# A decoder layer with a top-2 mixture of experts: earlier float16 routing, residual added in the expert results, a written-out program with another order of the batch steps

## Chip, cores and metric

One NeuronCore of a Trainium2 chip runs the whole layer in one launch. The metric is the device time in microseconds. TensorE is called PE, VectorE DVE, ScalarE ACT, GpSimd POOL, and SP is the engine that only issues DMAs.

## What is computed

x and a context have 16 batches of 128 tokens with 256 features. Three sublayers, each followed by a layer norm of the sum with its input:

```
x = layernorm(x + attn(x))        # linear attention: softmax of q over features, of k over tokens
x = layernorm(x + xattn(x, ctx))  # 16 heads of 16 features, softmax over 128 context tokens
g = gelu(x @ wg1 + bg1); probs = softmax(g @ wg2)      # 8 experts
gates = probs where among the 2 highest, else 0
h = gelu(x @ w_in[e]); o = h @ w_out[e]                # 256 -> 512 -> 256
x = layernorm(x + sum_e gates[e] * o[e])
```

## The kernel before

**Batch pipeline.** The two attention sublayers are cut into steps of one batch (128 tokens on 128 partitions). Each engine has its own order of steps, written as words `step/lag`: in turn i of the pipeline the step works on batch i minus lag. The first eight turns and the last six are written out, the others run in a hardware loop of two turns. Names of buffers that come in pairs alternate with the batch. The steps of PE in short: xcT turns x and the context, qv, kk and kv2 are projections (each as three float16 products), qk turns the softmaxes, st, oT and ao are the linear attention and its output, x1T and q2 the second query, nat computes scores once for their row maxima (mx on DVE, turned in mT), sc computes them again with the maxima subtracted, ex on ACT is the exponential (L638), pv the sums, ao2 the output, x2T turns the result, gh is the hidden layer of the router. The `through(...)` lines of PE are waits that free a PSUM bank; `B_...`, `NAT_BANK` and `SC_BANK` say which bank a step uses. SP loads x and the context, stores each finished batch twice into `x2d` in HBM (the rows of first and second choice), and in turns 4 and on loads a piece of expert weights (`weights`), which ACT and DVE split into a high and a low float16 half (`ewh`, `ewl`); 12 of the 16 pieces are done in the pipeline, four behind it, since the exponentials use the place of the last two experts.

**Routing.** Behind the pipeline PE computes the logits of all 16 batches (`gate_logits`), DVE the softmax and both choices with 128 columns at a time, PE counts with `before` and `ones` how many tokens of each expert come ahead of each token, and DVE works out for every choice its slot: a column of 128 places (`column`) and the place in it (`place_in`). Tiles have 256 slots, there are `MAXT` = 23 of them with 46 columns of 128 in use. `HOT` (one-hot over places), `HOTC` (one-hot over columns) and `COLS` (that times the row number and times the gate) are float32 and written for four batches at once; 32 matmuls HOT x COLS give `home`, the HBM row of each slot, and `gate`, its weight.

**Expert tiles.** POOL gathers the rows of a tile with two indirect DMAs (`gather`, L510, four buffers TX) and scatters the results with two more (`put`, L519). PE turns tile t+2 (`tile_turn`, L1331), projects tile t+1 up and tile t down, in this order in each turn; each projection is 24 matmuls of 256 columns. ACT and DVE split the turned tile into float16 halves, ACT does the gelu into `HF` (L687), DVE casts it to `HH` (L988) and subtracts for `HL` (L990), ACT multiplies the result by the gate into `Y` (`gated`, L699). Four tiles are one turn of a hardware loop. `gather(t+4)` waits for the transposes of tile t, and stands ahead of `put(t)` in POOL's order.

**Tail.** SP has loaded x2 back into `rows_all` during the routing, and loads both results (`parts`) of four batches at a time. POOL adds the first, DVE the second and the statistics, POOL raises to the power -1/2, ACT normalizes, SP stores.

Of the kernel before, what the change touches and what calls it, by code (L numbers as in the profile page):

```python
# [42 lines left out]
GT = 4  # L43
# [4 lines left out]
TR = 4  # L48
MAXI = -(-MAXT // TR)
MAXC = MAXI * TR * HALVES  # L50
SPARE = MAXC * P
MAGIC = 1.5 * 2 ** 23
# [10 lines left out]
def decoder_layer(nc, x, ctx, wpack, rows, vecs, wg1, bg1, wg2, w_in, w_out, out):  # L63
    x2d = nc.dram_tensor("x2d", (2 * NB * S + SPARE, D), f32).ap()
    parts = nc.dram_tensor("parts", (2 * NB * S + SPARE, D), f32).ap()
    es = ExitStack()
    with es:
# [6 lines left out]
        def sem(name):  # L74
# [60 lines left out]
        EX = [EW[:, 6 + p, :, :].rearrange("q l n -> q (l n)").bitcast(f32)  # L135
              .rearrange("q (u j t) -> q u j t", u=4, j=4) for p in range(2)]
# [7 lines left out]

        x_v = x.rearrange("(i p) s d -> i p s d", p=2)
        ctx_v = ctx.rearrange("(i p) s d -> i p s d", p=2)
        rows_v = rows_all[:].rearrange("q (i p) d -> q i p d", p=2)
        spare_v = x2d[2 * NB * S:2 * NB * S + SPARE].rearrange("(i p f s) d -> i p s f d", p=2, f=MAXC // NB, s=S)
        x2d_v = [x2d[k * NB * S:(k + 1) * NB * S].rearrange("(i p s) d -> i p s d", p=2, s=S) for k in range(2)]
# [7 lines left out]
        lmax = sb("lmax", [P, NB])  # L157
# [3 lines left out]
        PR = sb("PR", [P, NB, NE])  # L161
# [4 lines left out]
        along = sb("along", [P, P])  # L166
        spare_i = sb("spare_i", [P, MAXC], mybir.dt.int32)
# [6 lines left out]
        top = sb("top", [P, 2, NB])  # L174
        rest = sb("rest", [P, NB, NE])
# [4 lines left out]
        counts = sb("counts", [P, NE])  # L180
        over = sb("over", [P, NE, NB])
# [4 lines left out]
        SL = sb("SL", [P, NB, NE])  # L186
        spick = sb("spick", [P, 2, NB, NE])
        slot_f = sb("slot_f", [P, 2, NB])
        column = sb("column", [P, 2, NB])
        place_in = sb("place_in", [P, 2, NB])  # L190
        shift = sb("shift", [P, 2, NB])
# [3 lines left out]
        passed = sb("passed", [P, MAXI * TR, NE])  # L195
        texp_f = sb("texp_f", [P, MAXI * TR])
        texp = sb("texp", [P, MAXI * TR], mybir.dt.int32)
# [5 lines left out]
        TX = [sb(f"TX{k}", [P, HALVES, D]) for k in range(TR)]  # L203
# [7 lines left out]
        HOT = [weights[:, 2048 * k:2048 * k + 2048].rearrange("p (b t) -> p b t", b=NB) for k in range(2)]  # L211
        COLS = rows_all[:].rearrange("p b d -> p (b d)")[:, 0:2 * NB * 2 * MAXC]\
            .rearrange("p (k b v c) -> p k b v c", k=2, b=NB, v=2)
        HOTC = scratch[:, 0:2 * NB * MAXC].rearrange("p (k b c) -> p k b c", k=2, b=NB)
        gate_v = gate[:].rearrange("q (i k f) -> q i k f", k=TR, f=HALVES)
        texp_v = texp[0:1, :].rearrange("q (i k) -> q i k", k=TR)
# [46 lines left out]
        s_gg, s_l_ps, s_lsb = sem("s_gg"), sem("s_l_ps"), sem("s_lsb")  # L263
        s_gh, s_gcp = sem("s_gh"), sem("s_gcp")
        s_ewld = [sem(f"s_ewld{q}") for q in range(2)]
        s_cnt_sel = sem("s_cnt_sel")
        s_spare, s_cnt_ps, s_slot = sem("s_spare"), sem("s_cnt_ps"), sem("s_slot")
        s_x2ld = sem("s_x2ld")
        s_hot, s_cols, s_tab_ps, s_table = sem("s_hot"), sem("s_cols"), sem("s_tab_ps"), sem("s_table")
        s_tld = [[sem(f"s_tld{k}{f}") for f in range(HALVES)] for k in range(TR)]  # L270
# [9 lines left out]
        s_fs0, s_fnm = sem("s_fs0"), sem("s_fnm")  # L280
# [16 lines left out]
        def within(t):  # L297

            return not isinstance(t, int) or t < MAXT

        def pipeline(eng, order, emit):
# [4 lines left out]
            def iteration(half, odd, live):  # L306
                for step, lag in steps:
                    if lag in live:
                        at = odd - lag
                        emit(step, 2 * half + at, at % 2, half + at // 2)  # L310

            def peeled(i):
                iteration(i // 2, i % 2, [lag for lag in range(last + 1) if 0 <= i - lag < NB])
            for i in range(8):
                peeled(i)
            with eng.Fori(4, NB // 2) as half:
                for odd in range(2):
                    iteration(half, odd, range(last + 1))
            for i in range(NB, NB + last):
                peeled(i)  # L320
# [5 lines left out]
        def _(sp):  # L326
# [19 lines left out]

            def expert_part(e, p, piece):

                sp.wait_ge(s_ewl, piece - 1)
                sp.dma_start(EWF[p].rearrange("p (k n) -> p k n", k=(KC, HC)[p]), (w_in, w_out)[p][e])\  # L350
                  .then_inc(s_ewld[p], 16)

            def emit(step, b, p, half):
# [4 lines left out]
                if step == "weights" and past(b, 4):  # L358
                    if past(b, 6):
                        sp.wait_ge(s_ewl, b - 5)  # L360
                    else:
                        sp.wait_ge(s_wsp_l, KC * 3)
# [36 lines left out]
        def _(pool):  # L399
# [104 lines left out]
            def gather(t):  # L504

                if t >= TR:
                    pool.wait_ge(s_tT, t - TR + 1)
# [917 lines left out]
```

## Time and profile before

| | us |
|---|---|
| median of 3 runs | 479.18 |
| lowest, highest | 477.68, 480.66 |
| the profiled execution | 477.68 |
| its span, first to last instruction | 475.9 |
| PE, DVE, ACT, POOL busy | 378.0, 300.8, 220.3, 261.6 |

An engine counts as busy while an instruction of it runs, waits and the issue of DMAs not counted. The chain that ended last is followed back from the last instruction through what released each; 71% of it is PE.

### The profile page before, as it was taken

How to read it: one execution, taken by the hardware profiler on the slowest of the kernel's cores; microseconds unless marked ns; L12 is line 12 of the kernel's file. 1: busy time of each engine (PE TensorE's matmuls, PEld its weight loads, DVE VectorE, ACT ScalarE, POOL GpSimd, SP SyncE). 2: the span in 40 equal slices, each digit the busy share in tenths (PEclk: the TensorE clock that was granted, in tenths of full speed). 3: DMA queues.
4: the chain of work that ended last, by engine and by line, in shares of the span. 5: the costliest groups of instructions: out<-in, count | busy, mean ns of one | idle time of the engine just before them, and what ended most of it. 6: DMA issues, size and time to landing. Idle time of an engine off the chain costs nothing.

```text
span 475.9 us, 12660 instructions
## 1 busy us (share of the span) xinstructions
PE 378.0 (79%) x4153; PEld 310.2 (65%) x4154; DVE 300.8 (63%) x731; ACT 220.3 (46%) x527; POOL 261.6 (55%) x312
## 2 busy tenths in 40 slices
PE   3687999999999999999967272699999999997000
PEld 1566777777777777777646262488889898996000
DVE  2658788888888888888620695265555555553092
ACT  2234766666666666665535100344444444443015
POOL 7244466565666666666441004427777777753392
PEclk9999999999999999999985557599999999999555
DMA  7113111334332233411134004702232322221653
GB/s 254 54 46 106 25 38 43 112 123 125 123 120 68 71 105 121 154 55 59 56 112 143 0 2 132 244 25 90 93 95 88 95 93 90 97 66 56 226 192 133
DMA packets 33045, 46.83 MB, mean 98 GB/s; under 512 B 3953, under 2 KB 27121, under 8 KB 33009
## 3 DMA queue, kind: packets, MB, share of 16 engines
q1 hardware_dynamic: 28592, 34.29, 22.3%
q0 software_dynamic: 4416, 12.06, 7.9%
q8 instruction: 22, 0.36, 0.3%
q14 instruction: 15, 0.11, 0.1%
HBM read 27.73 MB, written 18.61 MB: 97 GB/s over the span
## 4 chain that ended last, share of the span: by engine, by line
PE 71%; DVE 13%; ACT 5%; DMA 4%; issue 3%; POOL 2%; SPq 0%; ACTq 0%; POOLq 0%; DVEq 0%
PE bank L294 24%; PE bank L1360 12%; PE bank L1051 11%; PE bank L1056 4%; PE bank L1265 3%; PE bank L1250 3%; PE bank L1269 3%; PE bank L1331 2%; ACT EW L638 2%; PE bank L1165 2%; PE bank L1150 2%; PE bank L1071 1%; PE bank L1167 1%; DMA scratch<-w_out 1%; DVE fst L1019 1%
## 5 line engine op out<-in xcount | busy, mean ns | idle before, releaser
L510 POOL DMA_INDIRECT TX<-x2d,home x46 | 53.4, 1162 | 52.2 <-issue 51.0
L294 PE MATMUL bank<-QS,EW 128*128 128x256 f16 x368 | 66.2, 278 | 0.7 <-DVE XB L979 0.7
L519 POOL DMA_INDIRECT parts<-QKT,home x46 | 45.6, 991 | 38.0 <-ACT QKT L699 27.0
L446 POOL TENSOR_TENSOR rstd<-veps,neghalf 128x1 f32<-128x1 f32 x48 | 37.4, 779 | 41.3 <-DVE veps L773 41.1
L1360 PE MATMUL bank<-EW,QV 128*128 x368 | 55.2, 273 | 0.6 <-DVE R L990 0.4
L294 PE MATMUL bank<-XB,EW 128*128 128x256 f16 x184 | 51.2, 278 | 0.0
L988 DVE CAST QV<-scratch 128x512 f16<-128x512 f32 x46 | 22.7, 494 | 39.8 <-ACT scratch L687 39.8
L687 ACT ACTIVATE scratch<-bank 128x512 f32<-128x512 f32 x46 | 25.0, 595 | 41.2 <-PE bank L294 41.2
L453 POOL TENSOR_SCALAR X<-R,mv,rstd 128x256 f32<-128x256 f32 x32 | 39.8, 1245 | 5.7 <-POOL rstd L446 5.7
L869 DVE TENSOR_REDUCE NM<-bank 128x4 bf16<-128x512 f32 x64 | 39.6, 681 | 2.5 <-issue 1.3
L294 PEld LDWEIGHTS bank<-QS,EW 128*128 x368 | 36.7, 100 | 5.8 <-issue 1.1
L1360 PEld LDWEIGHTS bank<-EW,QV 128*128 128x128 f16 x368 | 35.7, 98 | 5.6 <-issue 1.4
L638 ACT ACTIVATE EW<-bank 128x512 f32<-128x512 f32 x64 | 33.0, 602 | 10.6 <-PE bank L1250 10.6
L699 ACT ACTIVATE QKT<-bank,gate 128x256 f32<-128x256 f32 x46 | 19.3, 470 | 38.0 <-PE bank L1360 38.0
L1360 PE MATMUL bank<-EW,R 128*128 x184 | 35.1, 273 | 0.0
L294 PE MATMUL bank<-XCTh,weights 128*128 128x128 f16 x256 | 27.5, 222 | 8.0 <-ACT EW L638 8.0
L294 PE MATMUL bank<-weights,XCTh 128*128 128x512 f16 (+1 forms) x128 | 32.2, 341 | 1.6 <-DVE XCTl L779 1.6
L990 DVE TENSOR_TENSOR R<-scratch,QV 128x512 f16<-128x512 f32 x46 | 32.3, 702 | 1.6
L979 DVE TENSOR_TENSOR XB<-bank,QS 128x512 f16<-128x512 f32 x23 | 15.9, 691 | 23.6 <-ACT QS L565 23.5
L294 PEld LDWEIGHTS bank<-XCTh,weights 128*128 128x128 f16 x256 | 21.1, 99 | 10.8 <-ACT EW L638 10.4
L466 POOL TENSOR_TENSOR QE<-QE,qrec 128x256 f32<-128x256 f32 x16 | 9.9, 622 | 33.0 <-DVE qrec L817 33.0
L1331 PE MATMUL bank<-ident,TX 128*128 128x128 f32 x92 | 14.7, 287 | 12.9 <-DVE EW L972 12.6
(197 smaller groups left out, 948.6 us busy)
## 6 DMA issues: line engine op xcount, KB each, us to landing
x2d<-blank SPq DMA_DIRECT2D x16, 384.0 KB, 4.0
scratch<-w_in SPq DMA_DIRECT2D x8, 512.0 KB, 3.8
scratch<-w_out SPq DMA_DIRECT2D x8, 512.0 KB, 3.8
x2d<-X SPq DMA_DIRECT2D x32, 128.0 KB, 3.5
EW<-parts SPq DMA_DIRECT2D x8, 512.0 KB, 7.6
XC<-x SPq DMA_DIRECT2D x16, 128.0 KB, 3.0
XC<-ctx SPq DMA_DIRECT2D x16, 128.0 KB, 2.8
rows_all<-x2d SPq DMA_DIRECT2D x4, 512.0 KB, 8.5
```

The lines of the kernel that those rows point to most:

```text
L294: last = pe.matmul(dst, a(c), b(c), start=(c == 0 and i == 0), stop=(c == n - 1 and i == 2))
L446: pool.tensor_tensor(rstd[n][p][:], veps[n][p][:], neghalf[:, 0:1], ALU.pow).then_inc(s_rs[n], 1)
L453: pool.tensor_scalar(dst, src, mv[n][p][:, 0:1], rstd[n][p][:], ALU.subtract, ALU.mult).then_inc(signal, 1)
L510: pool.indirect_dma_start(TX[t % TR][:, f, :], None, x2d, bass.IndirectOffsetOnAxis(ap=home[:, HALVES * t + f:HALVES * t + f + 1], axis=0))\
L519: pool.indirect_dma_start(parts, bass.IndirectOffsetOnAxis(ap=home[:, HALVES * t + f:HALVES * t + f + 1], axis=0), Y[t % 2][:, f, :], None ...
L638: act.activation(EX[p][:, u, :, :], chunks(bank[SC_BANK[u]], 4), ACT.Exp, scale=DH ** -0.5)\
L687: act.activation(HF[k % 2][:, 2 * g:2 * g + 2, :], bank[2 * (k % 2) + g][:, :].rearrange("p (h t) -> p h t", h=2), ACT.Gelu, scale=1.0 / W ...
L869: dve.tensor_reduce(NM[p][:, u, 0:4], chunks(bank[NAT_BANK[u]], 4), AX.X, ALU.max, negate=True).then_inc(s_mx, 1)
L990: dve.tensor_tensor(HL[k % 2][:, part, :], HF[k % 2][:, part, :], HH[k % 2][:, part, :], ALU.subtract)\
L1051: last = pe.matmul(dst, a(c), b(c), start=(c == 0), stop=(c == KC - 1))
L1331: last = pe.transpose(bank[6 + k % 2][:, c * TW + f * P:c * TW + (f + 1) * P], TX[k][:, f, c * P:(c + 1) * P], ident[:])
L1360: last = pe.matmul(bank[4 + k % 2][:, f * D:(f + 1) * D], a[k % 2][:, h, f * P:(f + 1) * P], b[:, h, :], start=(h == 0 and i == 0 and f == 0),
```

## The change

- Pipeline: new orders and lags on all engines, other PSUM banks and waits of PE, everything written out, no hardware loop. `x1b` writes to four buffers (halves of TX) instead of `rows_all`, and the exponentials to `rows_all`, so that all 16 pieces of expert weights pass through the pipeline, from turn 2 on.
- Router: logits, choices, counts and ranks of the first 12 batches (`EARLY`) run within the last turns of the pipeline, ahead of the last x2T, those of the last four behind it. The choices are taken from the logits, the probabilities come later and only for the gates.
- HOT, COLS and the new COLG are float16 and written one batch and one choice at a time with per-partition scalars. COLS holds the row number, COLG the gate in two float16 parts. `home` and `gate` come from two sets of 32 matmuls each; PE does the second ahead of the first `tile_turn`.
- The stored rows are half of x2 (the norm gets 4 times the variance), and DVE adds the gathered row to gate times result in `gated`. So both results hold half of the residual, and x2 is not loaded back. The gelu of the router and of the experts has its scale doubled.
- Expert tiles: ACT does the gelu twice from PSUM, into HF and HH. `gather(t+4)` comes behind `put(t)` and waits for `Y` of tile t.
- Tail: groups of two batches, results loaded on SP's and ACT's queues, additions alternating between DVE and POOL.

```diff
-GT = 4
+GT = 2
+EARLY = 12
...
-        COLS = rows_all[:].rearrange("p b d -> p (b d)")[:, 0:2 * NB * 2 * MAXC]\
+        COLS = weights[:, 2048:2048 + NB * MAXC].bitcast(f16).rearrange("p (k b c) -> p k b c", k=2, b=NB)
+        COLG = rows_all[:].rearrange("p b d -> p (b d)")[:, 0:2 * NB * MAXC].bitcast(f16)\
...
-        B_XC, B_QV, B_KK, B_QK, B_ST, B_O, B_S0, B_AO, B_X1, B_KV = 4, 0, 7, 0, 1, 3, 4, 6, 3, 2
-        B_Q2, B_Q2B, B_MT, B_PV, B_AO2, B_X2, B_GH, B_BO2 = 5, 0, 5, 7, 1, 0, 6, 5
-        NAT_BANK, SC_BANK = (0, 7, 6, 5), (2, 1, 4, 3)
+        B_XC, B_QV, B_KK, B_QK, B_ST, B_O, B_S0, B_AO, B_X1, B_KV = 3, 3, 4, 7, 5, 0, 5, 0, 1, 1
+        B_Q2, B_Q2B, B_MT, B_PV, B_AO2, B_X2, B_GH, B_BO2, B_FOLD = 2, 6, 7, 2, 5, 6, 3, 6, 2
+        NAT_BANK, SC_BANK = (5, 4, 0, 6), (1, 3, 4, 7)
...
+            for i in range(NB + last):
                 for step, lag in steps:
...
-            pipeline(pool, "pw0/2 qn/1 n1/2 xb/0 x1b/2 n2/5 nr/4 qs/0", emit)
+            pipeline("qs/1 nr/5 pw0/2 x1b/3 qn/1 n2/6 xb/0 n1/2", emit)
...
-                if t >= TR:
-                    pool.wait_ge(s_tT, t - TR + 1)
+                if t >= NX:
+                    pool.wait_ge(s_y, 2 * (t - NX) + 2)
...
-                pool.wait_ge(s_y, 2 * t + 2)
                 for f in range(HALVES):
+                    pool.wait_ge(s_y, 2 * t + f + 1)
...
             for t in range(MAXT):
-                if t + TR < MAXT:
-                    gather(t + TR)
                 put(t)
+                if t + NX < MAXT:
+                    gather(t + NX)
...
-            pipeline(act, "ex0/4 ex1/4 ex2/4 ex3/4 XCTh/0 qkT/1 X2T/6 K2/2 X1T/2 MTc/3 V2/2 lns/4 rec/4 ewh/0 "
-                          "gcp/6 OT/1 qe/0 ke/0 QM0/2", emit)
+            pipeline("XCTh/0 qkT/1 K2/2 V2/2 lns/4 X1T/2 MTc/3 rec/4 ke/0 OT/1 X2T/6 qe/0 ex0/3 ex1/3 "
+                          "QM0/2 ex2/3 ex3/3 ewh/0 gcp/6", emit)
...
+                    for dst, signal in ((HF, s_hf), (HH, s_hh)):
+                        act.activation(dst[t % 2][:, 2 * g:2 * g + 2, :], chunks(bank[2 * (t % 2) + g], 2, TW),
+                                       ACT.Gelu, scale=2.0 / WSCALE).then_inc(signal, 1)
...
+                for b in range(lo, hi):
+                    for k in range(2):
+                        dve.tensor_scalar(HOT[k][:, b, :], along_h[:], place_in[:, k, b:b + 1], None, ALU.is_equal)\
+                           .then_inc(s_hot, 1)
...
+                    if b == NB - 1:
+                        dve.wait_ge(s_l_ps, EARLY // 4)
+                        choose(0, EARLY, bank[B_LG])
+                        dve.wait_ge(s_cnt_ps, 1)
+                        rank_and_place(0, EARLY, bank[B_PL])
+            pipeline("XCTl/0 mx2/3 mx3/3 kmax/0 STm/1 s2/5 qvsb/0 qmax/0 O2T/4 ewl/1 s0/1 QM1/2 qsum/0 "
+                          "R1/1 krec/0 R2/4 s1/1 mx0/2 mx1/2", emit)
...
+                    dve.tensor_scalar(COLS[:, k, b, :], along_h[:, 0:MAXC], column[:, k, b:b + 1], number_f[:, k, b:b + 1],
+                                      ALU.is_equal, ALU.mult).then_inc(s_cols, 1)
...
+            for b in range(NB):
+                for k in range(2):
+                    for v, value in enumerate((top, top_l)):
+                        dve.tensor_scalar(COLG[:, k, b, v, :], along_h[:, 0:MAXC], column[:, k, b:b + 1], value[:, k, b:b + 1],
+                                          ALU.is_equal, ALU.mult).then_inc(s_colg, 1)
...
+            def gated(t):
+                dve.wait_ge(s_dn, t + 1)
+                for f in range(HALVES):
+                    if t >= 2:
+                        dve.wait_ge(s_put[t % 2][f], 16 * (t // 2))
+                    dve.scalar_tensor_tensor(Y[t % 2][:, f, :], bank[4 + t % 2][:, f * D:(f + 1) * D],
+                                             gate[:, HALVES * t + f:HALVES * t + f + 1], TX[t % NX][:, f, :],
+                                             ALU.mult, ALU.add).then_inc(s_y, 1)
...
+            for t in range(MAXT):
+                if t + 2 < MAXT:
+                    tile_low(t + 2)
+                if t + 1 < MAXT:
+                    hidden_low(t + 1)
+                gated(t)
...
+                    if b == NB - 1:
+                        for g in range(EARLY // 4):
+                            gate_logits(g)
                 if step == "x2T":
+                    if b == NB - 1:
+                        counts_before()
...
-            pipeline(pe, "xcT/0 qk/1 ao2/5 x1T/2 x2T/6 pv/4 mT/3 st/1 qv/0 gh/6 oT/1 kk/0 q2/2 ao/1 sc/3 nat/2 "
-                         "kv2/1", emit)
+            pipeline("kv2/2 nat/3 xcT/0 qk/1 pv/4 kk/0 st/1 x1T/2 mT/3 qv/0 x2T/6 oT/1 sc/3 q2/2 ao/1 "
+                         "ao2/4 gh/6", emit)
...
+            for b in range(NB):
+                for k in range(2):
+                    n = 2 * b + k
+                    pe.wait_ge(s_colg, 2 * n + 2)
+                    last = pe.matmul(bank[B_GATE][:, 0:2 * MAXC], HOT[k][:, b, :],
+                                     COLG[:, k, b, :, :].rearrange("p v c -> p (v c)"),
+                                     start=(n == 0), stop=(n == 2 * NB - 1))
```

## Rows read from the trace of the kernel before

**Rows 1.** Stretches: length, busy us (instructions) of PE, PEld, DVE, ACT, POOL, clock, DMA, GB/s.
```profile
96.00:206.40 110.40, 105.81 (x1418) 82.44 (x1416) 94.06 (x241) 72.78 (x193) 70.34 (x88) 1.00 0.34 109
...
256.20:304.07 47.87, 21.54 (x122) 20.50 (x122) 27.71 (x79) 7.84 (x11) 10.38 (x9) 0.57 0.30 103
304.07:438.12 134.05, 133.24 (x1188) 117.64 (x1188) 68.21 (x114) 54.90 (x112) 86.03 (x82) 0.98 0.25 81
438.12:475.90 37.78, 0.00 (x0) 0.00 (x0) 15.51 (x44) 9.03 (x18) 19.28 (x11) 0.55 0.55 180
```

**Rows 2.** Waits of PE, 96 to 206: us in total, times, longest.
```profile
PE bank L294 <- ACT EW L638: 4.6, 8, 0.7
```

**Rows 3.** Timeline, last batch to first tile: start, us, engine, line, operation, count.
```profile
247.20 2.08 PE L1051 MATMUL bank<-weights,NT 128*128 128x256 f32 x4 [2.55 <-POOL NT L496]
...
252.86 0.69 PE L1056 MATMUL bank<-ident,X 128*128 128x128 f32 x2 [1.58 <-POOL X L453]
...
256.22 6.99 PE L1071 MATMUL bank<-wg_f,scratch 64*128 64x8 f32 x32
...
265.17 0.29 DVE L908 TENSOR_REDUCE top<-PR 128x16 f32<-128x128 f32 x1
...
269.17 1.14 PE L1308 MATMUL bank<-selh,ones 128*128 128x128 f16 x16
...
301.42 1.94 PE L1331 MATMUL bank<-ident,TX 128*128 128x128 f32 x8 [12.64 <-DVE EW L972]
304.07 0.39 PE L294 MATMUL bank<-QS,EW 128*128 128x256 f16 x1 [0.71 <-DVE XB L979]
```

**Rows 4.** Timeline of POOL in the expert tiles.
```profile
359.59 0.99 POOL L510 DMA_INDIRECT TX<-x2d,home  x1 [0.30 <-issue]
360.89 0.96 POOL L510 DMA_INDIRECT TX<-x2d,home  x1 [0.30 <-issue]
```

**Rows 5.** Timeline around one expert tile, PE and ACT.
```profile
343.56 0.60 PE L1331 MATMUL bank<-ident,TX 128*128 128x128 f32 x4
...
349.23 0.60 PE L1331 MATMUL bank<-ident,TX 128*128 128x128 f32 x4
...
343.86 0.84 ACT L699 ACTIVATE QKT<-bank,gate 128x256 f32<-128x256 f32 x2 [1.55 <-PE bank L1360]
...
346.90 1.09 ACT L687 ACTIVATE scratch<-bank 128x512 f32<-128x512 f32 x2 [1.71 <-PE bank L294]
```

**Rows 6.** Timeline of DVE, narrow operations.
```profile
109.84 0.61 DVE L832 SCALAR_TENSOR_TENSOR ST<-bank,krec,blockmask 128x128 f32<-128x128 f32 x2
...
114.43 0.73 DVE L860 TENSOR_SCALAR QM<-bank,mask,bq2m 128x128 f32<-128x128 f32 x2
...
289.06 0.19 DVE L959 CAST home<-table 128x48 int32<-128x48 f32 x1
289.16 0.20 DVE L960 COPY gate<-bank 128x48 f32<-128x48 f32 x1
```

**Rows 7.** Chain that ended last, ahead of a put.
```profile
439.03 0.70 issue
```

**Rows 8.** Line L510, the gather, 309 to 432.
```profile
DMA to landing us min/median/max: 2.7/3.3/3.3
```

**Rows 9.** Stretches around pauses of PE; columns as in rows 1.
```profile
22.00:25.00 3.00, 3.00 (x9) 1.26 (x8) 0.75 (x2) 0.00 (x0) 0.00 (x0) 0.50 0.56 175
...
38.30:40.00 1.70, 0.00 (x0) 0.00 (x0) 1.56 (x7) 1.00 (x4) 0.00 (x0) 1.00 0.00 0
...
247.50:250.00 2.50, 2.20 (x6) 1.33 (x5) 0.65 (x2) 0.26 (x1) 0.00 (x0) 0.50 0.37 120
```

**Rows 10.** A stretch of the tail; columns as in rows 1.
```profile
446.00:456.00 10.00, 0.00 (x0) 0.00 (x0) 4.46 (x11) 0.00 (x0) 5.90 (x3) 0.50 1.08 351
```

**Rows 11.** Timeline of DVE in the tail.
```profile
451.46 1.23 DVE L1017 TENSOR_TENSOR rows_all<-rows_all,EW 128x1024 f32<-128x1024 f32 x1 [16.29 <-POOL rows_all L536]
...
468.14 0.16 DVE L1011 SCALAR_TENSOR_TENSOR fnm<-fmv,frs 128x4 f32<-128x4 f32 x1 [1.06 <-POOL frs L543]
```

More of the change, by code:

```diff
@@ L295, in split3, with pipeline @@
             return last
-        def within(t):
-            return not isinstance(t, int) or t < MAXT
-        def pipeline(eng, order, emit):
+        def pipeline(order, emit):
             steps = [(word[:-2], int(word[-1])) for word in order.split()]
             last = max(lag for _, lag in steps)
-            def iteration(half, odd, live):
+            for i in range(NB + last):
                 for step, lag in steps:
[L308 to L320, printed above, removed]
+                    if 0 <= i - lag < NB + 2 * (step in ("weights", "ewh", "ewl")):
+                        emit(step, i - lag, (i - lag) % 2, (i - lag) // 2)
         block = es.enter_context(nc.Block())
@@ L691, in gated @@
-            def gated(i, k):
-                t = TR * i + k
-                act.wait_ge(s_dn, t + 1)
-                if past(t, 2):
-                    act.wait_ge(s_put[k % 2][0], 16 * (TR // 2 * i + k // 2))
-                if past(t, 2):
-                    act.wait_ge(s_put[k % 2][1], 16 * (TR // 2 * i + k // 2))
-                for f in range(HALVES):
-                    act.activation(Y[k % 2][:, f, :], bank[4 + k % 2][:, f * D:(f + 1) * D], ACT.Copy,
-                                   scale=gate_v[:, i, k, f:f + 1]).then_inc(s_y, 1)
@@ L763, in constants @@
                 small(dve.tensor_copy(down8[:], down8_i[:]))
+                small(dve.tensor_copy(along_h[:], along[:]))
+                small(dve.tensor_scalar(bounds[:], along[:, 0:NE], float(TW), None, ALU.mult))
             def stats(n, p, b, src):
@@ L923, in _ @@
+            small(dve.tensor_tensor(over[:], total.unsqueeze(2).to_broadcast([P, NE, NE]),
+                                    bounds[:].unsqueeze(1).to_broadcast([P, NE, NE]), ALU.is_gt))
             small(dve.tensor_reduce(ntile[:], over[:], AX.X, ALU.add))
@@ L925, in _ @@
             small(dve.tensor_reduce(start[:], ahead[:], AX.X, ALU.add))
-            small(dve.scalar_tensor_tensor(SL[:], start[:].unsqueeze(1).to_broadcast([P, NB, NE]), float(TW), place,
-                                           ALU.mult, ALU.add))
-            for k in range(2):
-                small(dve.tensor_tensor(spick[:, k, :, :], sel[:, k, :, :], SL[:], ALU.mult))
-                small(dve.tensor_reduce(slot_f[:, k, :], spick[:, k, :, :], AX.X, ALU.add))
-            small(dve.tensor_scalar(column[:], slot_f[:], 1.0 / P, -(P - 1) / 2 / P, ALU.mult, ALU.add))
@@ L957, in _ @@
-            dve.wait_ge(s_tab_ps, 1)
-            small(dve.tensor_tensor(table[:], bank[6][:, 0:MAXC], spare_f[:], ALU.add))
-            dve.tensor_copy(home[:], table[:]).then_inc(s_table, 1)
-            dve.tensor_copy(gate[:], bank[6][:, MAXC:2 * MAXC]).then_inc(s_table, 1)
-            small(dve.tensor_tensor(end[:], start[:], ntile[:], ALU.add))
-            small(dve.tensor_tensor(passed[:], end[:].unsqueeze(1).to_broadcast([P, MAXI * TR, NE]),
-                                    along[:, 0:MAXI * TR].unsqueeze(2).to_broadcast([P, MAXI * TR, NE]), ALU.is_le))
+            rank_and_place(EARLY, NB, bank[B_PL3])
@@ new lines, in _ @@
+            tile_low(0)
+            tile_low(1)
+            dve.wait_ge(s_gate_ps, 1)
+            gates = bank[B_GATE][:, 0:2 * MAXC].rearrange("p (v c) -> p v c", v=2)
+            scaled = 1.0 / (GSCALE * WSCALE)
+            small(dve.tensor_scalar(gate_l[:], gates[:, 1, :], scaled, None, ALU.mult))
+            dve.scalar_tensor_tensor(gate[:], gates[:, 0, :], scaled, gate_l[:], ALU.mult, ALU.add).then_inc(s_gate, 1)
+            dve.wait_ge(s_gate, 1)
+            hidden_low(0)
+            for t in range(MAXT):
+                if t + 2 < MAXT:
+                    tile_low(t + 2)
+                if t + 1 < MAXT:
+                    hidden_low(t + 1)
+                gated(t)
```

571 lines of the change are left out of this document (275 added, 296 removed).

## The prediction

> **What bounds the kernel now.** I read the table of stretches first [rows 1]. TensorE (PE) is the bound in two of the four stretches: the batch pipeline (105.81 us busy of 110.40) and the expert tiles (133.24 of 134.05). Between them lies a chain of 47.87 us in which PE works at a mean clock of 0.57, and behind the tiles 37.78 us without PE. The waits of PE in the pipeline come next [rows 2]: one wait alone, for the ACT exponential L638, 4.6 us in eight batches, so 0.57 us each. The timeline of the routing [rows 3] shows what the chain between is made of, that of POOL [rows 4] how close POOL runs to the tile period, and the rows around one tile [rows 5] where the signals stand from which the change hangs its waits.
>
> **Pipeline.** The new order, banks and waits of PE replace 0.57 us of waiting a batch. I laid the new orders beside each other with the durations of the steps: kv2 uses bank 1, whose exponential is four steps of PE (q2, ao, ao2, gh) ahead, the row maxima are cut in two so that XCTl no longer queues behind four of them, and DVE, 94.06 us busy of 110.40 [rows 1], still fits. PE then waits for nothing, 14 batches x 0.57 = 8.0 us. Writing the program out removes a pause at the end of each turn of the loop, some 0.7 us in all; the ramp may lose 1 us, as kv2 moves from one step of lag to two, and there are two more expert pieces in early, unhurried batches. Sum -7.7. Bounds: -9 and, if the order brings a stall of its own of the old size, +2.
>
> **Routing.** All times here on the clock of the trace before. ao2 of the last batch begins at 247.20 and takes 2.08 at the low clock [rows 3]. Before, the last x2T follows at 252.86. Now PE puts the logits of 12 batches behind ao2: 32 matmuls took 6.99, so 24 take 5.2, from 249.3 to 254.5. DVE chooses: 12 operations at about 0.29 [rows 3] to 258.1. PE, which waits for that ahead of x2T, counts: 17 matmuls took about 1.24 (the 16 of the row and the one ahead of them) [rows 3], 25 take 1.8, so x2T goes at 259.9 instead of 252.86. That is the price of the early half: 7.0 us on the path of the last batch. From there 3.5 us as before to the gelu (1.2 less of queueing in ACT, whose first gelus now run earlier), 263.4; eight logit matmuls 1.75, 265.2. DVE meanwhile ranks (1.65) and writes 24 HOT tiles one by one.
>
> What a tile costs is the open price. A pair of two-pointer operations on 128 columns took 0.73, a pair with one pointer 0.61 [rows 6], so at most 0.37 and 0.31 each; two plain operations on 48 columns start 0.10 apart [rows 6], so at least that. Take off 0.08 for 48 columns instead of 128, and the two-pointer upper end is 0.29. Since the pair of QM has the same form (two pointers, one instruction per tile), I stay nearer to it: 0.22 for COLS and COLG, 0.20 for HOT. 24 HOT are 4.8, DVE is free at 265.6; choice of four batches (11 x 0.22) 268.0; counts and wake 0.6; tile counts and starts 1.0; rank 1.3; 8 HOT 1.6; first columns 1.1: 273.6. 32 COLS x 0.22 = 7.0, the last matmul and the table 0.9: home at 281.5 against 289.25 (end of L959 [rows 6]), 7.75 earlier. But PE now has the gate matmuls ahead of its first transpose, and they wait for COLG: 1.45 (expert numbers) + 1.45 (probabilities) + 64 x 0.22 = 14.1 + 0.3, then 2.65 from the first transpose to the first up projection (301.42 to 304.07 [rows 3]): 301.45 against 304.07. Sum -2.6. Bounds: at 0.10 a tile -15.2, at the upper ends +3.
>
> Here a rule speaks against the change: the Trainium skill, "VectorE: DVE Perf Modes", section on the TRN2 errata, says that each DVE instruction pays a fixed latency, so that work in many small tiles costs more than in few large ones; the trace agrees as to the direction (0.10 between two operations of only 48 columns). The same page's perf-mode tier table gives tensor_scalar on 16-bit SBUF data four elements a cycle; by that a COLS or COLG tile would save about 0.04 and the sum would be some 4 us lower.
>
> The loads of the last four expert pieces (290.6 to 301.3 before, on the chain) go; they would be hidden by COLG.
>
> **Expert tiles.** PE's work per tile is the same: 5.67 from transpose to transpose (343.56, 349.23 [rows 5]). ACT goes from 2.5 to about 2.8 a tile (four gelus of 0.54, pair 1.09 [rows 5]), DVE stays near 3: both hidden. The loop's pause every four tiles goes: 4 x 0.27 = 1.1 us less. What isn't hidden is the gather. Before, gather(t+4) waits for the transpose of tile t, and is issued ahead of put(t). Now TX carries the residual until DVE has added it, so gather(t+4) stands behind s_y of tile t and behind both puts. Count from S, the start of PE's turn after down(t). The gelus of tile t+1 start 3.34 after the transpose (343.56, 346.90 [rows 5]); four end at +5.5, the second hidden_low at +6.3, that is S+0.6. gated starts there; ACT took 0.84 for the two halves, from 0.3 after S on (343.86 [rows 5]); DVE has the same size to do, so the first half is ready at S+1.05. POOL wakes 0.70 later [rows 7]: first put S+1.8. Then 1.30 from issue to issue [rows 4]: second put 3.1, first gather 4.4, second 5.7; landing 2.7 to 3.3 after issue [rows 8], I take 2.8 since 3.3 belongs to those held up while DVE cast, and the casts are gone: S+8.5. PE wants that tile at S+5.67, for its transpose is two tiles on. So PE stands 2.8 us. The wait pushes the next tile back too, whose gather then has time: every second tile waits. Tiles 4 to 22 are gathered late, PE turns 2 to 20, ten waits: +28.2 us. Behind each waits the whole of PE, and ACT and DVE with it. DVE's gelu split at the end of the last tile adds 0.2.
>
> What does PE's clock do in such a pause? It stayed at 1.00 through 1.70 us of idling (38.30), and was at 0.50 (1.2 GHz) behind the idling of 2.55 ahead of 247.20 [rows 3, 9]; a gap of 2.8 is past both. But PE runs without break otherwise, unlike ahead of 247, where it had paused 1.4 us seven us earlier. When it falls, some 3.2 us of work run at half speed (it was at 0.50 over the 3.00 from 22 on, all of them busy [rows 9]), 1.6 us lost. I take three of the ten: +4.8. Bounds 0 and 10 x 2.5.
>
> **Tail.** The puts start 0.4 earlier. The bytes loaded are the same 4 MB at 351 GB/s [rows 10], now on two queues, so the stream, which ran from 445 to 457.3, ends at 456.9. The reload of x2 goes, but it lay at 293 to 304 beside other work and off the end: nothing. DVE can start when 0.5 MB have landed (446.4) instead of behind 1 MB and a POOL addition of 2.35 (451.46 [rows 11]). Four groups took 16.7 from there to 468.14 [rows 11], with DVE held by POOL's long additions; now DVE adds half of them in 0.7, POOL the others beside it: 3.6 for four batches, 14.4 in all, 460.8. Two rows of ACT instead of four stand behind: 1.0. Sum -8.5, bounds -11 and -4.
>
> **Sum.** -7.7 - 2.6 - 1.1 + 28.2 + 0.2 + 4.8 - 8.5 = +13.3. The profiled execution took 477.68 (span 475.9 and 1.8 around it): 491.0. The median of the three runs is 1.5 above that execution; I leave the forecast at 491.
>
> **Rivals.** *The gather is hidden:* POOL is quicker from y to landing than its rows say, or gets ahead. For it: POOL has pauses of over 1 us every fourth tile now. Against: a wake of 0.70, three steps of 1.30 and a landing of 2.7 are 7.3 behind y, where 5.67 less 1.05 would be needed. It would give 491 - 28.2 - 4.8 = 458. Chance 0.14. *Vector tiles at 0.10:* routing -15.2 instead of -2.6, giving 478; the 48-column pair speaks for it, the pointer pairs against. Chance 0.09. *The clock falls at every pause* (the slow side): the place is PE's turn after each late gather, the price 1.6 to 2.5 each, and it decides from the point where 2.8 us of idling are enough each time, as 2.55 were at 247; +11 to +20: 502 to 511. Chance 0.12. A sentence on the page: the Trainium skill, "TensorE: Matmul & The Clock Gate", section "HAM oscillation", says that matmul bursts parted by DMA waits start at the low clock every time. *The new order brings its own stall:* PE at 13.8 a batch as before, giving 501. Chance 0.09. *The forecast:* 0.56, own range 478 to 502.
>
> **Range and chances.** A measurement of this kernel tells about 1% from no change. The 0.14 at 458 and the end above 506 stay out: 472 to 506. Faster by over 1% (under 474.4): the hidden gather, and a part of the cheap tiles together with a better order and tail, 0.19. Within 1%: 0.17, the cheap tiles and the low end of the forecast. Slower: 0.64.
>
> **What would show it.** POOL's gather issues in the tiles idle before them or directly behind puts, with PE's transposes L1331 waiting for a DMA of TX in every second tile, 2.8 us each; the tile stretch at 160 us or more. PE without waits for ACT L638 in the pipeline, a batch at 13.2. The last x2T behind s_sel, 7 us later counted from ao2. COLG at 0.22 each with PE paced by it. DVE at 3.6 us for four batches in the tail. The forecast is wrong if transposes never wait for TX, or if HOT, COLS and COLG come at 0.1.

## The result, and the profile after

The changed kernel takes 509.64 us (median of 12 runs), the kernel before 479.53 (12 runs). The ratio is 1.0595, interval 1.0562 to 1.0628; it leaves out five slow runs of the changed kernel (511.84 to 513.91, over 1.5% above its fastest), and the median of the other seven is 507.86. The forecast was 491.0 with a range of 472 to 506; the time lies above it either way. The profiled execution, one of the five, took 512.53 us; its span is 510.2.

The table of stretches of the changed kernel, cut at the same events as that of before [rows 1]: the first pv, eight quiet batches, the last batches up to the last ao2, that to the first up projection, the expert tiles, the tail. Columns as in rows 1.

```profile
0.00:62.55 62.55, 41.98 (x339) 31.46 (x343) 34.61 (x96) 22.39 (x57) 26.36 (x60) 0.89 0.30 97
99.83:207.30 107.47, 107.42 (x1423) 82.15 (x1417) 90.74 (x240) 69.80 (x192) 68.82 (x89) 1.00 0.36 110
207.30:255.31 48.01, 40.07 (x597) 29.16 (x591) 32.91 (x77) 28.61 (x72) 26.55 (x34) 0.99 0.31 96
255.31:307.07 51.76, 31.59 (x154) 20.26 (x154) 40.31 (x193) 7.84 (x15) 11.33 (x12) 0.50 0.15 47
307.07:477.70 170.63, 142.06 (x1188) 120.96 (x1188) 64.75 (x115) 59.92 (x113) 83.92 (x82) 0.94 0.20 63
477.70:510.20 32.50, 0.00 (x0) 0.00 (x0) 15.83 (x54) 8.62 (x16) 14.20 (x15) 0.53 0.63 206
```

PE is busy 107.42 of 107.47 us in eight batches: the wait for the exponential [rows 2] is gone, and a batch takes 13.43 us. In the tiles 28.6 of 170.6 us are idle. To place the loss in the batches I take the first, the 13th and the last pv (its 16 onesq matmuls) from the timelines of PE, first before, then after. A count under 16 means only that the window asked for ended within the group; the start is the same.

```profile
54.73 1.05 PE L1269 MATMUL bank<-EW,onesq 128*32 128x256 f32 x16
...
217.81 0.83 PE L1269 MATMUL bank<-EW,onesq 128*32 128x256 f32 x12
...
243.02 1.05 PE L1269 MATMUL bank<-EW,onesq 128*32 128x256 f32 x16
```

```profile
62.55 0.82 PE L1270 MATMUL bank<-rows_all,onesq 128*32 128x256 f32 x11
...
222.20 0.83 PE L1270 MATMUL bank<-rows_all,onesq 128*32 128x256 f32 x12
...
251.13 1.05 PE L1270 MATMUL bank<-rows_all,onesq 128*32 128x256 f32 x16
```

From these, with rows 1 and rows 3, the two profiled spans differ by 34.3 us as follows:

| part | before | after | difference | forecast |
|---|---|---|---|---|
| start, to pv of batch 0 | 54.73 | 62.55 | +7.8 | +1 |
| twelve batches | 163.08 | 159.65 | -3.4 | } |
| drain, pv 12 to pv 15 | 25.21 | 28.93 | +3.7 | } -8.7 together |
| pv 15 to ao2 15 | 4.18 | 4.18 | 0 | } |
| routing, to the first up | 56.87 | 51.76 | -5.1 | -2.6 |
| expert tiles | 134.05 | 170.63 | +36.6 | +32.1 |
| tail | 37.78 | 32.50 | -5.3 | -8.5 |

The forecast adds up to +13.3, so the trace lies 21.0 above it: 15.8 of that in the batches (the first, second and third row), 4.5 in the tiles, 3.2 in the tail, and -2.5 in the routing.

The tiles show the wait that was forecast. Waits of PE in the changed kernel, 307 to 478 (us in total, times, longest):

```profile
PE bank L1341 <- issue: 27.9, 12, 3.0
PE bank L301 <- DVE XB L953: 0.7, 1, 0.7
```

and the chain of waits around one of them (start, us, what):

```profile
363.57 0.49 DVE QKT L970
...
364.83 0.34 POOL parts L496
...
366.13 0.99 POOL parts L496
...
367.42 2.71 DMA TX<-x2d,home
370.13 1.90 issue
372.03 0.63 PE bank L1341 x4
```

It is read backwards: PE transposes a tile at 372.03, the gather of its first half began at 367.42, and that stood behind two puts, which wait for y, the result that DVE writes (L970), of the tile that used the buffer. The 1.90 named "issue" is the second half, issued at 368.72, whose landing the chain does not name. PE had finished its work at 369.07, so it stood for 2.96 us. From the start of PE's turn (363.23) to the transpose it is 8.8 us, where the count in the prediction gave 8.5.

### The profile page after: what moved, and what is told of

Read it like the earlier page. It is cut to its first block, busy times and chain, and to the rows that moved or that the text cites. A ratio compares the mean times of both kernels' runs of the same rounds, so it can differ in the third digit from the quotient of the medians.

```text
span 510.2 us, 12455 instructions
## 1 busy us (share of the span) xinstructions
PE 399.9 (78%) x4165; PEld 312.2 (61%) x4165; DVE 310.8 (61%) x858; ACT 221.3 (43%) x528; POOL 252.9 (50%) x316
## 4 chain that ended last, share of the span: by engine, by line
PE 55%; DVE 14%; issue 11%; DMA 8%; ACT 4%; POOL 4%; SPq 1%; DVEq 0%; ACTq 0%; POOLq 0%
PE bank L301 20%; PE bank L1037 11%; DMA TX<-x2d,home 6%; PE bank L1042 4%; PE bank L1266 3%; POOL parts L496 3%; DVE rows_all L946 3%; PE bank L1270 3%; PE bank L1252 3%; ACT QV L660 2%; PE bank L1373 2%; PE bank L1152 2%; PE bank L1341 2%; DMA bv<-rows 1%; PE bank L1167 1%
## 5 line engine op out<-in xcount | busy, mean ns | idle before, releaser
L301 PE MATMUL bank<-QS,EW 128*128 128x256 f16 x368 | 73.2, 296 | 0.7 <-DVE XB L953 0.7
L487 POOL DMA_INDIRECT TX<-x2d,home x46 | 48.6, 1057 | 41.9 <-DVE home L927 28.2
L301 PE MATMUL bank<-XB,EW 128*128 128x256 f16 x184 | 54.7, 297 | 0.0
L660 ACT ACTIVATE scratch<-bank 128x512 f32<-128x512 f32 x46 | 27.7, 601 | 56.4 <-PE bank L301 56.4
L870 DVE TENSOR_REDUCE NM<-bank 128x4 bf16<-128x512 f32 x64 | 40.8, 683 | 14.5 <-PE bank L1217 14.4
L435 POOL TENSOR_TENSOR QS<-QV,qmax 128x256 f32<-128x256 f32 x16 | 10.9, 679 | 76.8 <-DVE qmax L809 76.8
L541 ACT ACTIVATE QS<-bank 128x512 f16<-128x512 f32 x23 | 13.8, 599 | 79.1 <-PE bank L1341 79.1
L301 PEld LDWEIGHTS bank<-QS,EW 128*128 x368 | 39.1, 106 | 8.0 <-issue 1.0
L1341 PE MATMUL bank<-ident,TX 128*128 128x128 f32 x92 | 14.9, 289 | 27.9 <-issue 27.9
L614 ACT ACTIVATE rows_all<-bank 128x512 f32<-128x512 f32 x64 | 34.6, 598 | 3.8 <-PE bank L1252 2.8
L1341 PEld LDWEIGHTS bank<-ident,TX 128*128 128x128 f32 x92 | 10.8, 148 | 31.1 <-issue 30.4
L421 POOL TENSOR_TENSOR rstd<-veps,neghalf 128x1 f32<-128x1 f32 x48 | 26.9, 561 | 3.5 <-DVE veps L736 3.4
```

The source lines that it names most:

```text
L301: last = pe.matmul(dst, a(c), b(c), start=(c == 0 and i == 0), stop=(c == n - 1 and i == 2))
L421: pool.tensor_tensor(rstd[n][p][:], veps[n][p][:], neghalf[:, 0:1], ALU.pow).then_inc(s_rs[n], 1)
L487: pool.indirect_dma_start(TX[t % NX][:, f, :], None, x2d, bass.IndirectOffsetOnAxis(ap=home[:, HALVES * t + f:HALVES * t + f + 1], axis=0))\
L614: act.activation(EX[p][:, u, :, :], chunks(bank[SC_BANK[u]], 4), ACT.Exp, scale=DH ** -0.5)\
L660: act.activation(dst[t % 2][:, 2 * g:2 * g + 2, :], chunks(bank[2 * (t % 2) + g], 2, TW), ACT.Gelu, scale=2.0 / WSCALE).then_inc(signal, 1)
L870: dve.tensor_reduce(NM[p][:, u, 0:4], chunks(bank[NAT_BANK[u]], 4), AX.X, ALU.max, negate=True).then_inc(s_mx, 1)
```

## The experiments

**One more buffer.** The gather keeps its place behind s_y (the signal that y is written) and the puts, but has a tile more of time.

```
-NX = 4
+NX = 5
```

> The changed kernel with five TX buffers instead of four (NX = 5), nothing else. Theory, the gather behind s_y and both puts makes PE wait: with five buffers gather(t+5) is still issued behind put(t), some 8.8 us after PE's turn to tile t+2, but PE wants it only 11.5 us after, so it is hidden. The 27.9 us of waits ahead of the transposes and the 8.8 us of low clock in the tiles should both go: about 473 us, 36 less than the changed kernel, the tile stretch 134 us as before. Rival, the landing itself or the load on the queue (POOL 84 us busy of 170) is what holds PE: the waits stay at 2 us or more in many tiles and the time is above 495.

472.9 us, ratio 0.9899 (0.9843 to 0.9955). No wait ahead of a transpose is left, and the tile stretch is 132 us:

```profile
304.43:436.39 131.96, 131.39 (x1188) 117.32 (x1188) 64.69 (x114) 59.92 (x113) 86.39 (x80) 0.99 0.26 80
```

Of the 38.7 us less, 27.9 are the waits ahead of the transposes. Another 10.7 are busy time of PE (131.39 against 142.06): five stretches at the low clock, 8.3 to 8.5 in all, and some 0.16 us more of work around each pause, which is read from the distances of the transposes. Neither the landing (still 2.8 us) nor POOL's load holds PE.

**The order alone, on the kernel before.** The residual stays where it was.

```
             for t in range(MAXT):
+                put(t)
                 if t + TR < MAXT:
                     gather(t + TR)
-                put(t)
```

> The kernel before with one exchange in POOL's program: gather(t+4) behind put(t), which waits for the results y of tile t, instead of ahead of it. The residual stays out of the expert results. Theory, the place behind s_y and two puts alone carries the loss of the tile stretch: PE waits 2 to 3 us in 10 to 12 tiles and its clock falls in some: +28 to +38 us, 508 to 517. Rival, the four gelus of ACT and the reads of TX by DVE are part of it: under +20 us.

521.86 us, ratio 1.0889 (1.081 to 1.0967): +44, above the forecast of the theory and far from the rival's. The profiled execution is the longest of the four, 529.23; the others take 518.07 to 523.46, so +40 at the least. Waits of PE in its tiles (two groups for the same wait):

```profile
PE bank L1331 <- DMA TX<-x2d,home: 28.1, 8, 3.6
PE bank L1331 <- issue: 6.5, 2, 3.3
```

```profile
306.01:489.14 183.13, 147.96 (x1188) 124.38 (x1188) 66.08 (x114) 56.06 (x112) 85.34 (x82) 0.91 0.19 61
```

Ten pauses again, but 3.2 to 3.6 us each; the kernel before issues its first put only when both halves of y are there. PE's work took 147.96 us instead of 133.24: behind 8 of the 10 pauses the granted clock is 0.71 over the next 5.8 us, behind the other two 1.00. The place behind y and the puts is enough for the loss.

**The puts taken from ahead of the gather.** Four buffers; the gather still waits for y.

```
             for t in range(MAXT):
-                put(t)
                 if t + NX < MAXT:
                     gather(t + NX)
+                put(t)
```

> The changed kernel, four TX buffers, gather(t+4) issued ahead of the two puts of tile t but still behind both halves of y(t). Theory, of the 8.8 us between PE's turn and the data 2.6 are the two puts, the rest the wait for y, the wake, two issues and the landing: the data come 6.2 us behind, PE wants them after 5.8, waits of 0.3 to 0.6 us stay, and the clock stays up at them; the tile stretch is 137 to 143 us, the time 476 to 483. Rival, the wait for y alone is enough for the old loss (waits of 2 us or more remain and the clock falls): above 490.

480.19 us, ratio 1.0036 (1.0016 to 1.0056), as expected.

```profile
PE bank L1341 <- issue: 5.1, 8, 1.6
```

```profile
306.98:446.54 139.56, 133.71 (x1188) 116.67 (x1188) 64.87 (x114) 59.92 (x113) 84.73 (x82) 0.99 0.24 77
```

Two puts of 1.3 us ahead of the gather make the difference between 5.1 us of waits and 27.9, and behind these short pauses the clock stayed up. So of the 38.7 us the wait for y, which the residual needs, costs 7.6 when it stands alone (139.56 against 131.96), and the place behind the puts adds the rest, 31.1.

**The start, first attempt.** The bias products (bo, bo2) moved from behind kk(0) to behind qv(0).

```
                 if step == "kk":
...
                     feature_major(bank[B_KK], CK, XCTh[p], XCTl[p]).then_inc(s_k_ps, 1)
-                    if first:
-                        pe.wait_ge(s_wo_ld, 16)
...
-                             lambda c: wf[:, c, FO2:FO2 + D]).then_inc(s_bo2_ps, 1)
                 if step == "qv":
...
                     token_major(bank[B_QV][:, :], CQV, 2 * D, XCTh[p], XCTl[p]).then_inc(s_qv_ps, 1)
+                    if first:
+                        pe.wait_ge(s_wo_ld, 16)
...
+                             lambda c: wf[:, c, FO2:FO2 + D]).then_inc(s_bo2_ps, 1)
```

> The changed kernel with the two bias products (bo and bo2, which wait for the weights of Wo and for the load of bv) placed behind qv of batch 0 instead of behind kk, where they stood ahead of qv. Theory, 7.8 us of the changed kernel's start are lost because qv(0) stands behind those loads: qv(0) starts near 12.7 instead of 16.73 us, and 4 to 7 us go, 503 to 506 us. Rival, the start is slow because batch 1 waits for the shared bank 3 and for DVE, whatever the products do: under 1.5 us gained, or all of it given back at the next wait (the product of the mean, DVE's scaling of weights).

507.62 us, ratio 1.0614 (1.0545 to 1.0683): no gain in time that can be told from 1.0595. In its trace pv(0) is at 58.65. Chain of waits of the changed kernel, then of this one:

```profile
7.88 6.93 DMA bv<-rows
...
14.86 2.08 PE bank L1037 x4
16.94 2.47 PE bank L301 x6
...
19.50 0.70 DVE QV L790
```

```profile
6.07 8.34 DMA scratch<-wpack
...
14.43 1.06 ACT weights L530
...
15.56 0.57 issue
16.13 0.68 DVE weights L699
16.82 0.61 DVE QV L790
```

One wait gives way to the next: the new order of DVE has kmax ahead of QV, and behind kmax of batch 0 stands the low part of the third weight piece, whose load lands at 14.4. QV(0) still starts 2.7 us earlier than in the changed kernel's trace (16.82 against 19.50).

**The same on the kernel before.** Only the bias products put ahead of qv(0) there.

> The kernel before with the two bias products placed ahead of qv(0) instead of behind kk(0). Theory, their loads hold qv(0) until 17 us instead of 9.4 and all behind it: +5 to +8 us, 485 to 487. Rival, the first turns have slack for it (other loads are late there too): under +2 us.

484.18 us, ratio 1.0127 (1.0068 to 1.0186): +6.3, and pv(0) at 61.42 instead of 54.73. So the products alone cost the start most of what it lost. That the weight piece alone holds QV(0) as well is seen in the chain of the experiment ahead of this one; how much of the loss it keeps is read against more traces below.

**The start, both.** With five buffers, products behind qv(0) and weights_low(2) moved to behind qmax(0).

```
                 if step == "kmax":
...
-                    if first:
-                        weights_low(2)
                 if step == "qmax":
...
+                    if first:
+                        weights_low(2)
```

> The changed kernel with five TX buffers, with the bias products behind qv(0), and with the low part of the third weight piece taken by DVE behind qmax(0) instead of behind kmax(0), where it stood ahead of QV(0) and waited for a load that landed near 15 us. Theory, the start is lost to two loads that the new order put ahead of QV(0): QV(0) falls from 19.5 to near 13.5 us and the first pv from 60 to 62.5 us (profiled runs) to 55 or 56; the time is some 4.5 to 6 us under the five-buffer kernel's 472.9, so 467 to 468.5. Rival, the shared bank 3 and the new order of the later turns hold it as well: the first pv stays above 57.5 and the time above 470.

467.15 us, ratio 0.9775 (0.9743 to 0.9808), 5.8 us under the five-buffer kernel. QV(0) starts at 15.26 (batch 0 itself came 1.1 us later in this run than in the changed kernel's: 7.97 against 6.84), and pv(0) is near where the kernel before has it (54.73):

```profile
56.01 1.05 PE L1270 MATMUL bank<-rows_all,onesq 128*32 128x256 f32 x16
```

Five profiled runs with this start have it at 54.8 to 56.1 (mean 55.8), five with the changed kernel's own at 59.9 to 62.6 (mean 61.6), two with the old at 54.7 and 57.4. The products alone have it at 61.4, the weight piece alone at 58.7, about half of the loss, each in one trace. So the start costs about 5.5 us in the mean and 7.8 in the profiled run of the changed kernel, and the two loads are all of it that can be told: the wait of xcT(1) for the shared bank 3 (1.1 us in the changed kernel) has gone with them.

**x2T of the last batch ahead of the counts** (with five buffers).

```
                 if step == "x2T":
-                    if b == NB - 1:
-                        counts_before()
                     pe.wait_ge(s_x2, b + 1)
...
+                    if b == NB - 1:
+                        counts_before()
```

> The changed kernel with five TX buffers and x2T of the last batch ahead of the counts of the first twelve batches, so that it no longer waits for s_sel. My prediction put 6 to 7 us of the early half on the path through this x2T: if so, the last logits and with them first up come 5 us or more earlier, 467 to 468. Rival, DVE's 24 HOT tiles end as late as the last logits arrive (272.61 and 272.37 in the changed kernel's trace), so DVE is the path by itself: the logits come 5 us earlier and nothing else moves, first up within 1 us, the time within 1 us of 472.9.

473.29 us, ratio 0.9897 (0.9854 to 0.9939). The edit moved less than was expected of it. The x2T of batch 15 starts 10.47 us behind the last ao2 (254.26 here) instead of 11.82, since the logits of 12 batches and the x2T of batch 14 still stand ahead of it, and the last logits end 15.3 us behind that ao2 instead of 17.1:

```profile
264.73 0.69 PE L1042 MATMUL bank<-ident,X 128*128 128x128 f32 x2
...
268.54 1.05 PE L1058 MATMUL bank<-wg_f,scratch 64*128 64x8 f32 x8 [1.11 <-ACT scratch L537]
```

Nothing follows from these 1.7 us: the first up comes 51.9 us behind that ao2, against 51.8. DVE of the changed kernel shows why:

```profile
268.62 3.99 DVE L773 TENSOR_SCALAR weights<-along_h,place_in 128x128 f16<-128x128 f16 x24
...
272.52 0.18 DVE L746 TENSOR_REDUCE highest<-bank 128x4 f32<-128x32 f32 x1
...
278.01 1.39 DVE L773 TENSOR_SCALAR weights<-along_h,place_in 128x128 f16<-128x128 f16 x8
280.46 6.56 DVE L921 TENSOR_SCALAR weights<-along_h,column,number_f 128x48 f16<-128x48 f16 x32
```

DVE takes the last logits (L746) the moment its 24 HOT tiles end. It is the path from the first choice to the first transpose, as far as the trace and these 1.7 us can show; an x2T 6 us earlier was not tried.

**The tail.** Two experiments: no sums on POOL (with five buffers), and all loads on one queue (with the start mended as well).

```
                 rows = slice(GT * g, GT * g + GT)
-                if g % 2 == 0:
-                    sum_of_choices(g + 1)
...
-                if g % 2 == 0:
-                    dve.wait_ge(s_yld[g], 32)
-                    small(dve.tensor_tensor(rows_all[:, rows, :], PT[0][:, rows, :], PT[1][:, rows, :], ALU.add))
-                else:
-                    dve.wait_ge(s_fadd, g // 2 + 1)
+                dve.wait_ge(s_yld[g], 32)
+                small(dve.tensor_tensor(rows_all[:, rows, :], PT[0][:, rows, :], PT[1][:, rows, :], ALU.add))
```

> The changed kernel with five TX buffers and all eight sums of the two choices on DVE, none on POOL. Theory, POOL's additions give DVE nothing, since DVE's small operations beside them are held up (fve 1.10, 1.03 and 0.76 us instead of 0.17): DVE's part of the tail stays at 16 us within 0.7 and the time within 1 us of 472.9. Rival, POOL's four additions save their 0.70 us each on DVE: 2.8 us slower.

472.23 us, ratio 0.9875 (0.9833 to 0.9916), two runs, against 472.9. DVE's groups in the tail (busy us, mean ns of one), of the changed kernel and of this one:

```profile
L1010 DVE TENSOR_SCALAR fve<-fmv 128x2 f32<-128x2 f32 x8 | 4.3, 541 | 0.3
L1001 DVE TENSOR_TENSOR rows_all<-EW 128x512 f32<-128x512 f32 x4 | 2.7, 686 | 7.8 <-DMA EW<-parts 7.8
```

```profile
L998 DVE TENSOR_TENSOR rows_all<-EW 128x512 f32<-128x512 f32 x8 | 5.5, 686 | 8.0 <-DMA EW<-parts 7.8
...
L1005 DVE TENSOR_SCALAR fve<-fmv 128x2 f32<-128x2 f32 x8 | 1.4, 170 | 0.3
```

Four sums more cost DVE 2.8 us, and fve costs it 2.9 less: what POOL's additions take over, they take back by holding up a small operation of DVE.

```
             for g in range(NB // GT):
-                sp.dma_start(PT[0][:, GT * g:GT * g + GT, :],
+                for k in range(2):
+                    sp.dma_start(PT[k][:, GT * g:GT * g + GT, :],
...
-                act.dma_start(PT[1][:, GT * g:GT * g + GT, :],
```

> The kernel of the start experiment with all sixteen loads of the expert results on SP's queue, as before, none on ACT's. Theory, the loads are bound by bytes (350 GB/s on both ways), so the second queue changes nothing: DVE's first addition starts within 0.6 us of 8.75 us behind PE's last matmul, the time within 1 us of 467.15. Rival, the second queue halves the time to the first 0.5 MB or costs 2 us at the end of the program (in the changed kernel 4.7 us lie between the last byte moved and the end, before 2.4): the first addition a microsecond later, or the end 2 us earlier.

466.83 us, ratio 0.9762 (0.9711 to 0.9813), two runs, no difference from 467.15. DVE's first addition is 8.54 us behind PE's last matmul (8.75 with two queues), and the end of the span 7.7 us behind DVE's end either way.

**The drain.** First ao2 and R2 of batches 13 and 14 a turn later, then DVE's low parts of the last two expert pieces behind the last batch, then both; all on the kernel with the start mended.

```
+LATE = (13, 14)
...
+                    if step in ("ao2", "R2") and (lag == 5) != (i - lag in LATE):
+                        continue
```

with ao2/5 behind pv/4 in PE's order and R2/5 ahead of s2/5 in DVE's (and the waits of nat and ao2 for their shared bank 5 moved with them).

> The kernel of the start experiment (five TX buffers, start mended, 467.15) with ao2 and R2 of batches 13 and 14 one turn later, behind pv of the next batch, as the old order had all of them. From the first pv to the last the changed kernel takes 28.9 us for the last three steps (pv 12 to pv 15), the kernel before 25.2. Theory, in the drain PE stands at ao2 for POOL's NT of the same turn, which hides only while the turns are 13 us long, and nat of the last batch stands behind it: 2 to 4 us go, pv 12 to 15 in 25 to 27 us, the time 463.5 to 465.5. Rival, the row maxima on DVE pace these turns as nat has moved to the third turn: under 1 us.

467.19 us, ratio 0.9768 (0.9731 to 0.9806): nothing gained. The three drain steps took 26.7 us instead of 28.9, but R2 and its statistics now stand on DVE ahead of the last O2T, and the last ao2 comes 5.57 us behind the last pv instead of 4.18; and the first up follows 51.5 us behind that ao2 instead of 50.2, as the clock fell earlier.

```
-                if step == "ewl" and b >= 2:
...
+                if step == "ewl" and 2 <= b < NB:
+                    low_piece(b, p, half)
...
                     if b == NB - 1:
+                        for n in (NB, NB + 1):
+                            low_piece(n, n % 2, n // 2)
                         dve.wait_ge(s_l_ps, EARLY // 4)
```

> The kernel of the start experiment with DVE's low parts of the last two expert pieces moved out of the drain to where DVE waits for the first logits (3.9 us idle there). In the changed kernel POOL's NT of batches 13 and 14 took 1.23 and 1.24 us, that of 15 took 0.41; the second lies beside DVE's low part of a piece (246.25, 1.22 us). Theory, POOL is held by it: the NT take 0.41 again and the last pv comes 0.8 to 1.6 us earlier. Rival, what holds POOL is something else or the gain ends at the next wait: NT stays at 1.2, or the last pv moves by under 0.3 us.

465.7 us, ratio 0.9738 (0.9691 to 0.9786), two runs. POOL's line of NT in the drain of the changed kernel (ns min/median/max) and one of these operations here:

```profile
L471 POOL TENSOR_SCALAR NT<-NT x4: 405/1234/1235, 226.2 to 254.0; 128x256 f32<-128x256 f32 x4
```

```profile
239.08 0.41 POOL L471 TENSOR_SCALAR NT<-NT 128x256 f32<-128x256 f32 x1 [4.52 <-DVE NT L881]
```

The mechanism is right: the operation on POOL goes from 1.23 to 0.41 us, and pv 12 to pv 15 takes 27.3 instead of 28.9. The first up gains only 0.4 of it: it follows the last ao2 by 51.5 us instead of 50.2, and here too the clock fell earlier (0.69 over the first 1 us of that ao2, where the start experiment has 1.00).

> Five TX buffers, the start mended, ao2 and R2 of batches 13 and 14 a turn later and the last two expert pieces out of the drain, all together. If the parts of the theory add up: 462.5 to 465, 3% under the kernel before. If the two drain changes take the same gap: as the better of them alone, 464 to 466.

467.04 us, ratio 0.9762 (0.9733 to 0.9792): no better than either. Nothing that was tried in the drain moves the time by more than can be told.

## Why the prediction was wrong, point by point

**Pipeline: this step failed.** It was put at -7.7, with +2 as the worst; measured +8.1 in the profiled runs, which is 15.8 of the 21.0 us that the forecast is off by. The wait for L638 did go. Three things were missed. *The start:* "the ramp may lose 1 us" was +7.8 there, 5.5 usually. I laid the new orders beside each other for a quiet batch and not for batch 0, where kk ahead of qv on PE, and kmax ahead of QV on DVE, bring two loads (bv, and the third weight piece) ahead of the first QV. The products alone keep most of the loss, the weight piece alone about half of it. *The batch:* 13.43 us, not 13.2. Of 0.57 us of waiting only 0.37 came back, as PE's own busy time rose from 13.23 [rows 1] to 13.43 a batch; which neighbours in the new order cost that was not tried. *The drain:* +3.7. Shown are 1.6 of it, expert pieces that hold up POOL. Another 2.3 went when ao2 was moved back a turn, but both only up to the last pv. What keeps their gain from reaching the end was read from the traces (the last O2T, the clock), and not tried.

**Routing** was too small a gain, -2.6 against -5.1. The sizes of the tiles were nearly right and make up the difference: COLS 0.205 (6.56 for 32) and COLG 0.207 instead of 0.22 are 0.5 and 0.9 us over 32 and 64 tiles, HOT at 0.17 instead of 0.20 is 1.0 over 32. The x2T of the last batch came 6.2 us later behind its ao2 than before [rows 3], for which I had 7.0. Called a price on the path in the prediction, it was not the term that its sum went by: that has the last logits at 265.2 and DVE free of HOT at 265.6. The trace has 272.4 and 272.6, nearly level too, and the experiment with x2T ahead shows that 1.7 us less on PE's side give nothing. Two slips in the working did not matter: by its own terms DVE is free 0.7 later (259.9 + 1.65 + 4.8), which the counts, 1.15 us instead of 1.8, made up for, and the tiles at their upper ends give +7.6, not +3.

**Expert tiles** were right in mechanism, place and size of the wait. Ten waits of 2.8 us, 28.2, were forecast; 27.9 were measured, ten of 1.98 to 2.98 and two small ones. The clock was undersized: it fell behind five of the ten pauses, not three, at 1.7 us each (up took 4.30 instead of 2.63), so 8.5 us and not 4.8; that three were taken had no working behind it. PE's busy time is 8.8 above that of before in this stretch. The loop's pause was worth little: idle time outside these waits is 0.7 against 0.8.

**Tail** was oversized, -8.5 against -5.3. The earlier start came (4.6 of 5.0). DVE's part hardly shrank (16.2 us against 16.8 [rows 11]; I had 14.4): POOL's sums cost DVE's fve 2.9 us, as the experiment without them shows. ACT's end comes 1.7 nearer to DVE's, but the program ends 6.5 us behind ACT's last row and not 4.7. In the last 4.5 us or so of the span (before about 2) no byte is moved; one queue instead of two did not change it, and its cause is open.

**The rivals.** The gather is not hidden; with a fifth buffer it is, and the time was 473. Vector tiles came at 0.17 to 0.21, not at 0.10. The clock did not fall at every pause. The chance given to a stall of the new order's own (0.09) was for one in every batch; the stall came in batch 0 alone, with 5.5 to 7.8 us, where this rival had 10 for all batches together.

## What to carry to other kernels

Before an order of steps is changed, lay out the first turn by itself: which loads does each engine's queue reach, and what is queued behind them. When a buffer gets a second reader, count from that reader's signal through every DMA issue queued ahead of the refill; here two puts of 1.3 us turned 7.6 us of cost into 38.7, and one more buffer removed all of it. The changed kernel with five buffers and a mended start takes 467.15 us, 2.3% less than the kernel before.

## What the runs showed of the hardware

The clock behind a pause does not depend on its length alone; what else decides was not tried. In the changed kernel it fell behind pauses of 2.35, 2.97, 2.94, 2.07 and 2.89 us and stayed up behind ones of 2.97, 2.96, 2.98, 1.98 and 2.87; it fell behind 8 of 10 pauses of 3.2 to 3.6, and behind none of three of 0.89 to 1.59. Two stretches of equal work of the changed kernel, behind the pauses of 2.94 and 2.98 us (columns as in rows 1, the clock is the third figure from the end):

```profile
387.10:389.70 2.60, 2.60 (x18) 2.00 (x16) 0.69 (x1) 0.60 (x1) 1.99 (x3) 0.63 0.30 90
403.30:405.90 2.60, 2.60 (x27) 2.33 (x25) 0.69 (x1) 0.60 (x1) 1.99 (x3) 1.00 0.28 88
```

The first gets 18 matmuls done, at 1.2 GHz for most of it, the second 27. The Trainium skill, "TensorE: Matmul & The Clock Gate", section "HAM oscillation", has a kernel whose bursts, parted by DMA waits of some 3 to 5 us, start at the low clock every time. Here five of ten pauses of 2.0 to 3.0 us and 8 of 10 of 3.2 to 3.6 us did that.

POOL and DVE hold each other up in both directions. A tensor_scalar of POOL that takes 0.41 us alone took 1.24 beside DVE's low part of a weight piece, which reads two tiles of SBUF (1.22 us), and DVE's fve took 0.54 in the mean beside POOL's sums instead of 0.17. The first pair in the changed kernel's trace:

```profile
246.25 1.22 DVE L888 SCALAR_TENSOR_TENSOR EW<-scratch,EW 128x1024 f16<-128x1024 f32 x1
246.50 1.24 POOL L471 TENSOR_SCALAR NT<-NT 128x256 f32<-128x256 f32 x1 [4.53 <-DVE NT L876]
```

By the Trainium skill, "GPSIMD Engine Reference", section "1. Specifications", a DVE instruction with two SBUF inputs contends with GpSimd, and the first pair agrees.
